# Exponentials and Relu beside a graph row, cut into pieces between ScalarE's copies

## The edit

The exponentials of a graph row become four instructions of at most 1024 columns, of which the first stands ahead of the row's copies and the others between them; TensorE waits for each part ahead of the transposes that read it. In the steps beside a graph row the exponentials of tile i-1 are cut in the same way, up to four parts, and in steps of odd number the Relu of the next row into four pieces; each part or piece stands behind one copy of scores, and what is left follows the last copy. Each part writes its own sum; VectorE adds them up ahead of the reciprocal. The reciprocal of a tile moves from the start of the step to behind the second pass of the mask (even), behind the end of the row (odd), or into the search (steps without a row); that of a row moves behind the largest score of a tile. VectorE's second pass of the mask waits for each piece of the Relu. The order of the first three rows changes as the diff shows.

```diff
         gneg = sb("gneg", [P, 2])
-        gsum = sb("gsum", [P, 2])
+        gsum = sb("gsum", [P, 4])
+        gall = sb("gall", [P, 1])
         grec = sb("grec", [P, 2])
...
         rneg = sb("rneg", [P, 2])
-        rsum = sb("rsum", [P, 2])
+        rsum = sb("rsum", [P, 2, 4])
+        rall = sb("rall", [P, 2])
         rrec = sb("rrec", [P, 2])
...
 
+
+        PART = 2 * CH
+
+        def parts(w):
+            return [(a, min(a + PART, w)) for a in range(0, w, PART)]
+
+        assert len(parts(N)) == len(parts(NP)) == 4
+
+        def beside_row(first, i):
+            return row_masked(first, i) is not None or row_ended(first, i) is not None
+
         def rows_turned_before(i):
...
 
-                pe.wait_ge(g_exp, r + 1)
-
                 def turn(c):
                     n = row_turn(r, c)
+                    if c % 2 == 0:
+                        pe.wait_ge(g_exp, 4 * r + c // 2 + 1)
                     pe.wait_ge(pT_ready, n + 1)
...
 
-                if r not in edges and r > 0:
+                for k in range(PIECES):
+                    row_relu_piece(r, k)
+
+            def row_relu_piece(r, k):
+                if k == 0 and r not in edges and r > 0:
                     act.wait_ge(gneg_ready, r if r - 1 not in edges else r - 1)
-                nc.scalar.activation(edges_of(r)[:, 0:N], wh2[:, 0:N], ACT.Relu, bias=Whx[:, r, D:D + 1])\
+                a, b = N * k // PIECES, N * (k + 1) // PIECES
+                nc.scalar.activation(edges_of(r)[:, a:b], wh2[:, a:b], ACT.Relu, bias=Whx[:, r, D:D + 1])\
                     .then_inc(g_relu, 1)
 
-            def row_weights(r):
-                act.wait_ge(gneg_ready, r + 1)
-                nc.scalar.activation(row_of(r)[:, 0:N], row_of(r)[:, 0:N], ACT.Exp, scale=1.0 - ALPHA,
-                                     bias=gneg[:, r % 2:r % 2 + 1], accum_out=gsum[:, r % 2:r % 2 + 1])\
+            def row_weights(r, k):
+                if k == 0:
+                    act.wait_ge(gneg_ready, r + 1)
+                    if r >= 1:
+                        act.wait_ge(grec_ready, r)
+                a, b = parts(N)[k]
+                nc.scalar.activation(row_of(r)[:, a:b], row_of(r)[:, a:b], ACT.Exp, scale=1.0 - ALPHA,
+                                     bias=gneg[:, r % 2:r % 2 + 1], accum_out=gsum[:, k:k + 1])\
                     .then_inc(g_exp, 1)
...
             def row_out(r, between=None):
+
+                row_weights(r, 0)
                 for c in range(GC):
...
                         between()
+                    if c % 2 == 0 and c // 2 + 1 < 4:
+                        row_weights(r, c // 2 + 1)
                     n = row_turn(r, c)
...
             row_relu(1)
-            row_weights(0)
+            row_out(0)
             row_relu(2)
-            row_out(0)
-            row_weights(1)
             deviations(1, slice(0, 1))
...
             early_sims(1)
-            row_weights(2)
             row_out(1)
             weights(0, 0)
-            weights(1, 1)
             row_relu(AHEAD)
             row_out(2)
+            weights(1, 1)
             deviations(2, slice(1, 2))
...
 
+                    def exponentials_part(k):
+                        s = scores_of(first, i - 1)
+                        if k == 0:
+                            act.wait_ge(rneg_ready, base + i)
+                        a, b = parts((tile(first, i - 1) + 1) * P)[k]
+                        one = nc.scalar.activation(s[:, a:b], s[:, a:b], ACT.Exp, bias=rneg[:, 1 - q:2 - q],
+                                                   accum_out=rsum[:, 1 - q, k:k + 1])
+                        if b == (tile(first, i - 1) + 1) * P:
+                            one.then_inc(p_ready, 1)
+
                     def exponentials():
...
                         nc.scalar.activation(s[:, 0:w], s[:, 0:w], ACT.Exp,
-                                             bias=rneg[:, 1 - q:2 - q], accum_out=rsum[:, 1 - q:2 - q])\
+                                             bias=rneg[:, 1 - q:2 - q], accum_out=rsum[:, 1 - q, 0:1])\
                             .then_inc(p_ready, 1)
...
                     if m is not None:
-                        row_weights(m)
                         row_out(m, lambda: weights(base + (i + 2), q))
-                    if there(-1) and not early:
+
+                    if there(-1) and beside_row(first, i):
+                        n_parts = len(parts((tile(first, i - 1) + 1) * P))
+                    else:
+                        n_parts = 0
+                    n_relu = PIECES if r is not None and r + 1 < NT else 0
+
+                    def piece(k):
+                        if k < n_parts:
+                            exponentials_part(k)
+                        elif k - n_parts < n_relu:
+                            row_relu_piece(r + 1, k - n_parts)
+
+                    if there(-1) and not early and not beside_row(first, i):
                         exponentials()
-                    if r is not None and r + 1 < NT:
-                        row_relu(r + 1)
                     if there(0):
...
                                 .then_inc(s_ready, 1)
+                            piece(c)
+                        for k in range(chunks_of[t], n_parts + n_relu):
+                            piece(k)
                     if there(-2):
...
             def row_mask2(r):
-                dve.wait_ge(g_relu, r + 1)
                 e = edges_of(r)
-                masked[r] = [step(v.scalar_tensor_tensor(e[:, a:b], wh2[:, a:b], ALPHA / (1.0 - ALPHA), e[:, a:b],
-                                                         ALU.mult, ALU.add)) for a, b in pieces]
+                masked[r] = []
+                for k, (a, b) in enumerate(pieces):
+                    dve.wait_ge(g_relu, PIECES * r + k + 1)
+                    masked[r].append(step(v.scalar_tensor_tensor(e[:, a:b], wh2[:, a:b], ALPHA / (1.0 - ALPHA),
+                                                                 e[:, a:b], ALU.mult, ALU.add)))
 
...
             def row_denominator(r):
-                dve.wait_ge(g_exp, r + 1)
-                v.reciprocal(grec[:, r % 2:r % 2 + 1], gsum[:, r % 2:r % 2 + 1]).then_inc(grec_ready, 1)
+                dve.wait_ge(g_exp, 4 * r + 4)
+                k = step(v.tensor_reduce(gall[:, :], gsum[:, :], AX.X, ALU.add))
+                need(k)
+                v.reciprocal(grec[:, r % 2:r % 2 + 1], gall[:, :]).then_inc(grec_ready, 1)
 
...
             search(0, 0, 0, nothing, nothing)
+            search(1, 1, 1, nothing, nothing)
             row_denominator(2)
-            search(1, 1, 1, nothing, nothing)
             row_end(1)
...
                             dve.wait_ge(p_ready, base + (i - 1))
-                            v.reciprocal(rrec[:, q:q + 1], rsum[:, q:q + 1]).then_inc(rrec_ready, 1)
-
-                    if duo(first, i):
-                        tile_denominator()
+                            whole = rsum[:, q, 0:1]
+                            n = len(parts((tile(first, i - 2) + 1) * P))
+                            if beside_row(first, i - 1) and n > 1:
+                                k = step(v.tensor_reduce(rall[:, q:q + 1], rsum[:, q, 0:n], AX.X, ALU.add))
+                                need(k)
+                                whole = rall[:, q:q + 1]
+                            v.reciprocal(rrec[:, q:q + 1], whole).then_inc(rrec_ready, 1)
+
                     if e is not None:
...
                         row_mask2(m)
+                        tile_denominator()
                         row_mask3(m)
...
                         row_end(r)
+                        tile_denominator()
 
                     def largest():
-
-                        if m is not None:
-                            row_denominator(m)
                         if there(-1):
...
                             v.tensor_tensor(xs[:, u, :], xs[:, u, :], ps_y, ALU.add).then_inc(y_added, 1)
-                        if not duo(first, i):
+                        if m is None and r is None:
                             tile_denominator()
+                        if m is not None:
+                            row_denominator(m)
 
...
                         search(head_of(h, first, i + 2), base + (i + 2), q, mix, largest)

```

## The computation

```python
h   = layernorm(x)
Wh  = h @ W;  e = Wh @ a[:128] + (Wh @ a[128:]).T
e   = where(e > 0, e, 0.2 * e)
x   = x + elu(softmax(where(adj > 0, e, -9e15)) @ Wh)      # 3327 x 3327 scores

n   = layernorm(x)
q   = (n @ Wq) * 128 ** -0.5                               # 8 heads of 128
s, idx = top 16 of the product keys of n                   # for each node and head
w   = softmax(s)
k   = sum over 16 of w * keys_table[idx]
v   = sum over 16 of w * values_table[idx]
o   = softmax(causal(q @ k.T)) @ v                         # for each head
x   = x + concat(o) @ Wo
```

## Where the time went without the edit

| | before |
|---|---|
| median of 3 runs | 4543.12 us (4542.24 to 4546.3) |
| profiled execution | 4541.08 us |
| its span in the profile | 4539.2 us |
| mean granted TensorE clock | 0.804 of full speed |
| TensorE (PE) busy | 2788.8 us, 61% |
| VectorE (DVE) busy | 3421.2 us, 75% |
| ScalarE (ACT) busy | 1870.7 us, 41% |
| GpSimd (POOL) busy | 3228.3 us, 71% |

### One profiled run, no edit

The page is one execution under the profiler, slowest core; times in us unless marked ns, Lnnn a source line. Parts: engine busy times, 40 slices in busy tenths (PEclk is TensorE's granted clock), DMA queues, the critical chain, the costliest instruction groups (busy, mean ns, idle before and its releaser), DMA issues.

```text
span 4539.2 us, 54401 instructions
## 1 busy us (share of the span) xinstructions
PE 2788.8 (61%) x14056; PEld 2078.4 (46%) x14056; DVE 3421.2 (75%) x12471; ACT 1870.7 (41%) x4101; POOL 3228.3 (71%) x3340
## 2 busy tenths in 40 slices
PE   4555667677786466745675456744676366754577
PEld 3444545555554345533454244533455244533455
DVE  5888888877787677767777677767777677777774
ACT  3444445555554234522354234522344234532344
POOL 0777776665577777777777777777777777777774
PEclk9767888888898678957898678966889668976789
DMA  3454544444433333333333333333333333333332
GB/s 81 116 134 131 139 128 114 112 113 106 104 101 107 106 105 106 107 106 106 105 106 108 105 105 106 107 106 105 106 106 108 105 105 106 107 107 109 109 109 67
DMA packets 173875, 490.04 MB, mean 108 GB/s; under 512 B 55117, under 2 KB 62923, under 8 KB 170219
## 3 DMA queue, kind: packets, MB, share of 16 engines
q0 software_dynamic: 159744, 436.42, 33.9%
q1 hardware_dynamic: 13802, 49.92, 4.4%
HBM read 484.42 MB, written 1.70 MB: 107 GB/s over the span
## 4 chain that ended last, share of the span: by engine, by line
POOL 43%; issue 18%; PE 16%; DVE 14%; ACT 5%; DMA 3%; SPq 0%; POOLq 0%; DVEq 0%; ACTq 0%
POOL gath L422 43%; DVE psV L1105 5%; PE psO L562 4%; PE psO L501 4%; PE psS L584 3%; DMA gath<-in_kv_table,rowi 3%; DVE rneg L1143 2%; PE psT L484 2%; ACT short L795 1%; ACT srow L693 1%; PE psT L543 1%; ACT prT L647 1%; DVE topi L974 1%; DVE found L972 1%; DVE part L1033 1%
## 5 line engine op out<-in xcount | busy, mean ns | idle before, releaser
L422 POOL DMA_INDIRECT gath<-in_kv_table,rowi x3328 | 3226.7, 970 | 1262.8 <-issue 992.6
L1105 DVE SCALAR_TENSOR_TENSOR psV<-gath,wmix,psV 128x256 f32<-128x256 f32 x2912 | 1395.8, 479 | 526.6 <-DMA gath<-in_kv_table,rowi 504.5
L562 PE MATMUL psO<-vals,prT 128*128 128x128 f32 x5616 | 950.3, 327 | 958.5 <-ACT prT L647 958.5
L562 PEld LDWEIGHTS psO<-vals,prT 128*128 128x128 f32 x5616 | 862.8, 236 | 1024.0 <-ACT prT L647 914.1
L584 PE MATMUL psS<-keys,qT 128*128 128x512 f32 (+3 forms) x1568 | 849.7, 694 | 239.9 <-ACT keys L647 239.9
L647 ACT ACTIVATE prT<-psT 128x512 f32<-128x512 f32 (+3 forms) x979 | 513.0, 547 | 602.2 <-PE psT L543 419.5
L584 PEld LDWEIGHTS psS<-keys,qT 128*128 128x128 f32 x1568 | 312.5, 227 | 696.4 <-issue 260.8
L647 ACT ACTIVATE srow<-psS 128x512 f32<-128x512 f32 (+2 forms) x628 | 342.7, 553 | 418.9 <-PE psS L584 352.6
L543 PE MATMUL psT<-ident,srow 128*128 128x128 f32 x2256 | 373.5, 299 | 0.0
L734 ACT ACTIVATE fexp<-fin,fneg 128x16 f32<-128x16 f32 x208 | 63.7, 306 | 745.0 <-DVE fneg L1005 744.7
L1143 DVE TENSOR_REDUCE rneg<-srow 128x1 f32<-128x3072 f32 (+25 forms) x162 | 324.4, 2003 | 18.9 <-ACT srow L647 18.8
(11 more groups left out here) (147 smaller groups left out, 4030.8 us busy)
## 6 DMA issues: line engine op xcount, KB each, us to landing
gath<-in_kv_table,rowi POOLq DMA_INDIRECT x3328
srow<-in_adj SPq DMA_DIRECT2D x24, 1455.6 KB, 9.5
srow<-in_adj SPq DMA_DIRECT2D x23, 207.9 KB, 11.1
out_x<-xs SPq DMA_DIRECT2D x25, 64.0 KB
keys<-in_adj SPq DMA_DIRECT2D x1, 1455.6 KB, 14.5
vals<-in_adj SPq DMA_DIRECT2D x1, 1455.6 KB, 20.0
wq_now<-in_Wq SPq DMA_DIRECT2D x8, 64.0 KB, 2.2
wo_now<-in_Wo SPq DMA_DIRECT2D x8, 64.0 KB, 2.0
```

What stands on the lines that cost most here:

```text
L422: pool.indirect_dma_start(gath[:, q, k, :], None, kv_table, bass.IndirectOffsetOnAxis(ap=rowi[:, q, k:k + 1], axis=0))\
L562: one = mm(psO[:, 0:D], prT[:, turn_parity(first, i, c), b * P:(b + 1) * P], vals[:, own(first, i), j, :], start=(j == 0), stop=(j == tile ...
L1105: one = v.scalar_tensor_tensor(dst, gath[:, q, k, :], wmix[:, q, k:k + 1], kv_sum, ALU.mult, ALU.add)
```

## Forecast, written ahead of the run

Beside graph rows a chain alternating between TensorE and ScalarE was taken as the bound; 45 us from 15 wide rows plus 8 us from eight early rows, about 53 us off, gave 4,490 us, between 4,440 and 4,535.

## Measured

Change in run time: -0.75%.

The changed kernel takes 4510.9 us (median of 4 runs, 4510.58 to 4511.42) against 4544.71 us for the kernel before: 0.9925 of the time, with a 95% interval of 0.9911 to 0.9939. It is faster, by 34 us. The profiled execution has a span of 4509.1 us, 30 us less than before.

What follows compares the result with a forecast made beforehand.

Steps and rivals of the forecast that it cites:

- What bounds the stretch: Beside graph rows with wide tiles no engine is full; steps hang on a TensorE-ScalarE chain, VectorE waiting 146.9 us for the reciprocal.
- The row's exponentials: Ahead of a wide row's transposes: about 2 us go, less 0.5 us where parts delay copies.
- The scores of the odd step: Of 5.3 us of exponentials and Relu ahead of the scores most comes back; the gain is 1.3 us.
- The odd step behind the row: The reciprocal comes later behind the row, but 3 us of mixing no longer wait for it: about nothing net.
- The count of rows: 15 rows with wide tiles gain about 3 us each, 45 us; eight early rows about 1 us each, 8 us.
- The way to the other side: VectorE's mask waits for Relu pieces some 3 us later; 23 rows lose about 2 us each, less 1 us: 4,566 us.

## Looking back

### Why the prediction was right in direction but too large, and where its steps missed

The change made the kernel 34 us faster. The main cause is that a graph row's exponentials no longer stand whole ahead of the row's transposes: with that one part undone and all the rest kept, the kernel took 4543 us, 0.9995 of the time before, and with that part alone it was 23 us faster. The later reciprocals help too, 19 us alone. The gain stayed at 34 us, where 53 were forecast, because another part of the change, the tile's exponentials in parts between the copies of scores, took about 54 us away: with only that part undone the kernel took 4458 us, 0.9807 of the time before. That in a wide row (15 to 24, averaged) 2.4 us went where about 3 were forecast is in part luck: one term gave 1.6 us more than forecast, and two others 2.0 us less.

- **What bounds the stretch.** The prediction said that beside graph rows the steps hang on a chain between TensorE and ScalarE, with VectorE waiting for the reciprocal in it. That held: the row's exponentials in parts, alone, made the kernel 23 us faster, the later reciprocals alone 19 us, both together 50 us.
- **The row's exponentials.** Forecast was that about 2 us ahead of a wide row's transposes go, less 0.5 us for copies that parts delay. The stretch from the even step's output to the end of the row fell by 3.1 us, from 15.08 to 12.00 us. This term was too small by half: the deduction for delayed copies was not visible, and the prediction had no term for TensorE's clock. In that stretch the mean granted clock was 0.84 before and 0.96 after, and TensorE was busy for 11.22 us before and 9.60 after. In one row the first eight transposes took 1.94 us at 0.50, behind 3.67 us of idle time, and 1.06 us at 1.00, behind 1.75 us.
- **The scores of the odd step.** Forecast was that of the 5.3 us of exponentials and Relu taken from ahead of the scores all but 1.3 us returns as a cost, as pieces only begin behind the first copy and run on past the last. The mechanism is in the trace: the last of three Relu pieces ends 2.6 us behind the last copy of scores. Of the 20.42 us from the odd step's output to the even step's, 0.56 us went. But what spoiled it was the tile's parts, not the Relu: with whole tile exponentials the four Relu pieces fit between the copies, and put beside the scores they then brought 38 us (0.9891 of the time before with the Relu ahead of the scores, 0.9807 with it in pieces between the copies). With the tile's parts in the places ahead of them, the Relu pieces brought nothing that can be measured (0.9921 and 0.9925). So the 54 us are not the price of the parts alone: without Relu pieces beside the scores, the parts cost about 14 us, as of the 2.5 us that they cost a wide row up to the odd step's output 1.8 us come back in its keys and scores. With the Relu pieces there nothing comes back, and the even step's query and product take 1.4 us more.
- **The odd step behind the row.** Forecast was that a later sum of the tile and an earlier mixing cancel. This step failed. In wide rows the time from the end of the row to the odd step's output grew from 18.84 to 20.07 us, while the later reciprocals with all exponentials whole shortened it to 17.31 us. The parts make VectorE wait for the last sum ahead of its search, 2.52 us in one row and 3.35 us in another, and they let TensorE finish the scores early and then sit idle. In the second of these rows TensorE stood for 3.17 us, and the granted clock fell from 1.00 to 0.50, the lower level, about 0.4 us into the product; in the kernel before, behind 0.66 us, it stayed at 1.00. Over the wide rows it was 0.74 from the weights of the search to the output, before 0.92. By the Trainium skill (TensorE: Matmul & The Clock Gate, "What's actually happening") a gate lets TensorE run at 1.2 GHz by default and at 2.4 GHz once it is busy; the trace agrees in that both levels stand in it, and eight matmuls that began the product took 1.72 us where the clock fell, against 1.13.
- **The count of rows.** The sum took 15 rows at 3 us and eight at 1 us. The eleven rows from 14 to 25 gained 26.7 us, 2.4 us each; the twelve rows from 2 to 14 gained 6.7 us together, where about 20 were forecast, and the first three, whose order the change alters, lost 3.9 us, for which there was no term. Near 300 us VectorE was 91.0 us of 100 busy after the change, 92.6 before; but with the tile's exponentials whole the rows from 2 to 14 took 503.7 us, 8.9 us less than in the changed kernel, so the parts cost time there too.
- **The way to the other side.** The prediction named as the strongest way to a slower kernel that VectorE's mask would wait for the late Relu pieces. The wait came, 97.8 us against 10.6, but it does not carry the time: a kernel with the tile's parts in odd steps only had 103.7 us of it and was 0.5% faster than the changed one (0.9872 against 0.9925), and with the Relu put ahead of the scores again that wait was 0.5 us and the time stayed the same, while VectorE's wait for the tile's sum grew from 29.4 to 87.5 us.

Parts in the even step alone cost about 41 us, in the odd step alone about 30 us, in both 54 us. In a wide row the even step's parts cost 1.1 us up to the weights of the search and 1.9 us in the product behind it, where the mean granted clock was 0.73 against 1.00 with whole exponentials; the odd step's parts bring the keys 1.6 us sooner and cost 2.1 us in the scores and 1.5 us in the steps behind them. What stays open is how much of this is the clock alone: no run held it apart from the rest.

### What to carry to other kernels

Work put between copies is free only while it fits into the gaps: count the gaps, give them to the work that nobody waits for soon, and leave ahead of them what another engine waits for. When a change has several parts, measure them apart: here two brought 23 and 19 us, a third could bring 38 us, and a fourth, in the places of the third, took 54 us back. Before moving work out of the way of TensorE, look at what it then waits for; work that ends early may only lengthen the idle time of the next wait, and here the clock fell behind it.

### What the runs showed of the hardware

An exponential with a sum costs its start each time. One instruction of 2304 columns held ScalarE for 2.20 us (935.68 - 933.48); as three parts of 1024, 1024 and 256 columns the same work held it for about 2.75 us (1.13 + 1.13 + 0.49, between starts in the timeline of the changed kernel, 970.87 to 974.58). Behind each of them stands a read of the sum of 0.19 or 0.20 us. By the Trainium skill (ScalarE: Activation LUTs, "Rules for kernel authors") an instruction takes about 0.3 us and 0.83 ns for each element; 1024 columns then come to an estimate of 1.15 us, and the trace has 1.14.
